# Turning the quantised h by DMA transposes instead of TensorE and ScalarE

## The edit

The transposes of h and ScalarE's two copies of them are left out. SyncE's queue issues, once for each of the two halves of a slot, a transposing DMA of 128 x 768 float16 (704 columns of h and the 64 that follow) from `parts` to `hT`. The products of y for tile k - 6, formerly k - 5 at the end of the step, follow the transposes of x. VectorE adds y after the scale instead of ahead of it, and waits for the DMA before it overwrites `parts`. The last 64 rows of the two halves are two products of 64 rows each, formerly one of 128. The tables of idle products are shorter.

```diff
--- before.py
+++ after.py
@@ -976,11 +976,11 @@
     XB, HB = D // QBLOCK, inter // QBLOCK
     B = HB + XB
     W = inter + D
-    HC = 2 * inter // P
-    HT_FIRST = 8
+    HSIDE = -(-inter // P)
+    HC = 2 * HSIDE
     whole = inter // P
     rest = inter - whole * P
-    assert 2 * rest == P
+    assert 2 * rest == P and HSIDE * P <= W
     BANK = banks.shape[2]
     edge = inter - BANK
 
@@ -1030,13 +1030,12 @@
     high, low = sb("high", [P, 2, B, 2], BF16), sb("low", [P, 2, B, 2], F16)
     parts = sb("parts", [P, 2, 2, W], F16)
     xT = sb("xT", [P, 2, 2 * DC, P], F16)
-    hT_two = (sb("hT", [P, HC, P], F16),
+    hT_two = (sb("hT", [P, HC, P], F16)[:],
               before.quantizer.magic[:, 0:HC * P // 2].bitcast(F16).rearrange("p (c t) -> p c t", t=P))
     silu = sb("silu", [P, 2, inter])
     both_ps = banks[:, 0:3].rearrange("p b c -> p (b c)")
     gate_ps, up_ps = both_ps[:, 0:inter], both_ps[:, 3 * BANK - inter:3 * BANK]
 
-    hT_ps = banks[:, 7].bitcast(F16).rearrange("p (c t) -> p c t", t=P)
     y_ps = banks[:, 6, 0:D]
 
     xT_s_ps = banks[:, 5]
...
@@ -1087,10 +1087,8 @@
         sem("scan_step"), sem("gated_ready"), sem("pair_done"), sem("pair_added"))
 
     PARTS_IDLE = {3: 8, 18: 12}
-    GATE_IDLE = {1: 18, 2: 7, 10: 6, 12: 12, 13: 9, 14: 10, 19: 4, 20: 34, 21: 26, 22: 4, 24: 9, 25: 12}
-    NORM_IDLE = {16: 12, 17: 5, 18: 2}
-    FIRST_H_IDLE = {16: 3, 17: 3, 18: 10, 35: 7, 36: 7, 37: 7}
-    LAST_H_IDLE = {16: 5, 17: 5, 18: 3, 35: 3, 36: 4, 37: 3}
+    GATE_IDLE = {1: 18, 2: 7, 3: 6, 20: 18, 21: 10}
+    NORM_IDLE = {16: 12, 17: 12, 18: 12}
 
     span = (-3, turns + Y_BEHIND - 1)
     CLEARED = 7
@@ -1153,11 +1151,31 @@
 
         return HALF - (u % 2)
 
+    def hT_wait(eng, n):
+
+        m = through(n) - 1
+        eng.wait_ge(hT_loaded[m % 2], 2 * 16 * (m // 2 + 1))
+
     def sync(sp):
-        for j in range(tiles // STORE):
-
-            sp.wait_ge(y_added, tiles + j * STORE + STORE)
-            sp.dma_start(out_view[j], x_res[:, j * STORE:(j + 1) * STORE, :]).then_inc(stored, 16)
+        def turn_h(n):
+            slot, m = n + H_BEHIND, through(n) - 1
+            wait_some(sp, y_done, m - 1)
+            for side in range(2):
+                sp.wait_ge(parts_ready, 2 * slots_through(slot) - 1 + side)
+                sp.dma_start_transpose(hT_two[m % 2][:, side * HSIDE:(side + 1) * HSIDE],
+                                       parts[:, slot % 2, side, 0:HSIDE * P]).then_inc(hT_loaded[m % 2], 16)
+
+        def store(n):
+            j, odd = divmod(tile_of(n), STORE)
+            if n >= tiles and odd == STORE - 1:
+                sp.wait_ge(y_added, tiles + j * STORE + STORE)
+                sp.dma_start(out_view[j], x_res[:, j * STORE:(j + 1) * STORE, :]).then_inc(stored, 16)
+
+        for k in range(span[0], span[1] + 1):
+            if live(k - H_BEHIND - 2):
+                turn_h(k - H_BEHIND - 2)
+            if live(k - Y_BEHIND):
+                store(k - Y_BEHIND)
         sp.wait_ge(stored, 16 * (tiles // STORE))
 
     def gpsimd(pool):
@@ -1218,18 +1236,6 @@
         return step
 
     def tensor(pe):
-        def transpose_h(n, first, last_chunk):
-
-            sides = parts[:, (n + H_BEHIND) % 2]
-            for c in range(first, min(last_chunk, 2 * whole)):
-                o, at = c // whole, c % whole * P
-                last = nc.tensor.transpose(hT_ps[:, c - first], sides[:, o, at:at + P], ident16[:])
-            if last_chunk == HC:
-                for o in range(2):
-                    last = nc.tensor.transpose(hT_ps[o * rest:(o + 1) * rest, HC - 1 - first], sides[:, o, whole * P:inter],
-                                               ident16[:])
-            last.then_inc(hT_done, 1)
-
         def transpose_x(n):
             sides = parts[:, n % 2]
             for c in range(2 * DC):
@@ -1245,7 +1251,7 @@
             return last
 
         def feed_forward(k):
-            x, h = k - 2, k - 5
+            x, h = k - 2, k - Y_BEHIND
             if x == 0:
 
                 pe.wait_ge(before.masked_ready, before.groups)
@@ -1253,16 +1259,22 @@
                 pe.wait_ge(before.quantizer.high_ready, before.quantizer.highs_through(before.quantizer.last))
                 pe.wait_ge(before.quantizer.low_ready, before.quantizer.lows_through(before.quantizer.last))
             idle_products(nc, zeros, idle_ps, PARTS_IDLE.get(x, 0))
-            if slot_live(x):
-                pe.wait_ge(parts_ready, slots_through(x))
             if live(x):
-
+                pe.wait_ge(parts_ready, 2 * slots_through(x))
                 wait_some(pe, xT_ready, through(x - 1))
                 wait_some(pe, s_normT_ready, heads_before(k))
                 transpose_x(x)
             if live(h):
-                wait_some(pe, hT_ready, 2 * through(h - 1))
-                transpose_h(h, 0, HT_FIRST)
+                hT_wait(pe, h)
+                wait_some(pe, y_added, through(h - 1))
+                hT = hT_two[(through(h) - 1) % 2]
+                passes = ([(hT[:, o * HSIDE + c], downT[:, c]) for o in range(2) for c in range(whole)]
+                          + [(hT[0:rest, o * HSIDE + whole], downT[0:rest, whole]) for o in range(2)]
+                          + [(hT[:, c], downT_low[:, c]) for c in range(whole)]
+                          + [(hT[0:rest, whole], downT_low[0:rest, whole])])
+                for j, (part, w) in enumerate(passes):
+                    last = nc.tensor.matmul(y_ps, part, w, start=j == 0, stop=j == len(passes) - 1)
+                last.then_inc(y_done, 1)
             if live(x):
 
                 if x == 1:
@@ -1276,27 +1288,10 @@
                 state_space_transpose(k)
                 project(x, gateT, gate_ps, BANK, inter)
                 project(x, upT, up_ps, 0, edge).then_inc(gate_done, 1)
+                project(x, upT, up_ps, edge, inter).then_inc(up_done, 1)
             else:
                 idle_products(nc, zeros, idle_ps, NORM_IDLE.get(x, 0))
                 state_space_transpose(k)
-            if live(h):
-                idle_products(nc, zeros, idle_ps, FIRST_H_IDLE.get(x, 0))
-                pe.wait_ge(hT_ready, 2 * through(h) - 1)
-                transpose_h(h, HT_FIRST, HC)
-            if live(x):
-                project(x, upT, up_ps, edge, inter).then_inc(up_done, 1)
-            if live(h):
-                idle_products(nc, zeros, idle_ps, LAST_H_IDLE.get(x, 0))
-                pe.wait_ge(hT_ready, 2 * through(h))
-                wait_some(pe, y_added, through(h - 1))
-                hT = hT_two[h % 2]
-                passes = ([(hT[:, o * whole + c], downT[:, c]) for o in range(2) for c in range(whole)]
-                          + [(hT[:, 2 * whole], downT[:, whole])]
-                          + [(hT[:, c], downT_low[:, c]) for c in range(whole)]
-                          + [(hT[0:rest, 2 * whole], downT_low[0:rest, whole])])
-                for j, (part, w) in enumerate(passes):
-                    last = nc.tensor.matmul(y_ps, part, w, start=j == 0, stop=j == len(passes) - 1)
-                last.then_inc(y_done, 1)
             state_space_project(k)
             state_space_pair(k + 1)
 
@@ -1350,11 +1345,6 @@
                 act.wait_ge(xT_done, through(n))
                 wait_some(act, up_done, through(n - 2))
                 nc.scalar.activation(xT[:, p], xT_ps[:, 0:2 * DC], ACT.Identity).then_inc(xT_ready, 1)
-            n = k - 5
-            if live(n):
-                act.wait_ge(hT_done, 2 * through(n) - 1)
-                wait_some(act, y_done, through(n - 2))
-                nc.scalar.activation(hT_two[n % 2][:, 0:HT_FIRST], hT_ps, ACT.Identity).then_inc(hT_ready, 1)
             if slot_live(k - 1):
                 act.wait_ge(t_ready, slots_through(k - 1))
                 wait_some(act, rounded, slots_through(k - 2))
@@ -1364,10 +1354,6 @@
             state_space_evict(k)
             if k + 3 < tiles:
                 row_sums(k + 3)
-            n = k - 5
-            if live(n):
-                act.wait_ge(hT_done, 2 * through(n))
-                nc.scalar.activation(hT_two[n % 2][:, HT_FIRST:HC], hT_ps[:, 0:HC - HT_FIRST], ACT.Identity).then_inc(hT_ready, 1)
             n = k + 2
             if live(n):
                 act.wait_ge(sum_ready, through(n))
...
@@ -1553,11 +1539,6 @@
                 wait_some(dve, split_ready, slots_through(k - 2))
                 nc.vector.tensor_reduce(scale[:, p, s], by_block(t[:, cols]), AX_X, ALU.max,
                                         apply_absolute_value=True).then_inc(peaks, 1)
-            n = k - Y_BEHIND
-            if live(n):
-                dve.wait_ge(y_done, through(n))
-                nc.vector.scalar_tensor_tensor(tile(n), y_ps, units[:, 2:3], tile(n),
-                                               ALU.mult, ALU.add).then_inc(y_added, 1)
             if k in SOFT_STEP:
                 u = SOFT_STEP.index(k)
                 dve.wait_ge(log_ready, u + 1)
@@ -1568,6 +1549,11 @@
```

(20 more changed lines are left out.)

## What the kernel has to compute

```python
    def fp4_quant_dequant(x):
        """Blockwise FP4 (E2M1) quantize + dequantize along the last dim."""
        xb = x.reshape(shape[:-1] + (shape[-1] // BLOCK, BLOCK))
        scale = jnp.max(jnp.abs(xb), axis=-1, keepdims=True) / 6.0
        ...
        q = _GRID[idx] * jnp.sign(xn) * scale
        return q.reshape(shape)

    def fp4_linear(x, w):
        xq = fp4_quant_dequant(x)
        wq = fp4_quant_dequant(w)
        return jnp.einsum('bsk,nk->bsn', xq, wq)
    gate = fp4_linear(x, w_gate)
    y = fp4_linear(x, w_up)
    h = jax.nn.silu(gate) * y
    return fp4_linear(h, w_down)
    ...
    x = x + _L0_attn_a_ref(_layernorm(x, axis=-1), ...)
    x = x + _L0_ffn_ref(_layernorm(x, axis=-1), ...)
    x = x + _L0_attn_b_ref(_layernorm(x, axis=-1), ...)
    x = x + _L0_ffn_ref(_layernorm(x, axis=-1), ...)
```

## The kernel as it stood

| | us |
|---|---|
| median of 3 runs (lowest, highest) | 456.08 (453.69, 456.46) |
| span of the profiled execution, slowest core | 446.2 |
| spans of the 8 cores | 443.0 to 446.4 |
| TensorE (PE) busy | 372.6 (84%) |
| VectorE (DVE) busy | 364.6 (82%) |
| ScalarE (ACT) busy | 277.7 (62%) |
| GpSimd (POOL) busy | 201.7 (45%) |
| idle products (L318), 250 of them | 33.1 |
| transposes of h, 128 columns wide (L1226), 320 of them | 28.4 |
| mean granted TensorE clock of the cores | 0.938 to 0.958 |

### Profiler output for the unedited kernel

The page is one execution under the profiler, slowest core; times in us unless marked ns, Lnnn a source line. Parts: engine busy times, 40 slices in busy tenths (PEclk is TensorE's granted clock), DMA queues, the critical chain, the costliest instruction groups (busy, mean ns, idle before and its releaser), DMA issues. The chain is left out here.

```text
span 446.2 us, 9272 instructions; the slowest of 8 cores (443.0 to 446.4 us)
## 1 busy us (share of the span) xinstructions
PE 372.6 (84%) x3339; PEld 249.1 (56%) x3339; DVE 364.6 (82%) x721; ACT 277.7 (62%) x602; POOL 201.7 (45%) x283
## 2 busy tenths in 40 slices
PE   0946787986566989999998999998798999999996
PEld 0532554745454556666655656656555666666664
DVE  1289889698868799999997997985899899999863
ACT  2322244454368678888889549768768867775541
POOL 3232426244335566877586423642235333553330
PEclk9967999799756899999999999999999999999999
DMA  5770000000000000000000000000000000000000
GB/s 112 172 224 2 0 3 1 3 1 3 2 0 0 2 1 1 1 2 0 3 1 1 1 1 1 1 1 1 1 1 2 24 25 3 24 25 25 24 26 24
DMA packets 9615, 8.33 MB, mean 19 GB/s; under 512 B 1873, under 2 KB 9314, under 8 KB 9570
## 3 DMA queue, kind: packets, MB, share of 16 engines
q1 hardware_dynamic: 9570, 7.74, 6.5%
HBM read 5.64 MB, written 2.10 MB: 17 GB/s over the span
## 5 line engine op out<-in xcount | busy, mean ns | idle before, releaser
L1181 POOL TENSOR_TENSOR f_t<-f_t,f_inverse 128x960 f32<-128x960 f32 (+2 forms) x38 | 60.5, 1592 | 85.9 <-DVE f_inverse L1611 85.7
L1243 PE MATMUL banks<-gateT,f_xT 128*128 128x192 f16 (+1 forms) x384 | 67.6, 322 | 13.1 <-ACT f_xT L1352 12.9
L1243 PE MATMUL banks<-upT,f_xT 128*128 128x512 f16 (+1 forms) x384 | 67.5, 315 | 0.0
L1243 PEld LDWEIGHTS banks<-gateT,f_xT 128*128 128x128 f16 x384 | 33.8, 100 | 41.4 <-ACT f_xT L1352 19.8
L1581 DVE SCALAR_TENSOR_TENSOR f_total<-f_magic,f_t 128x960 f32<-128x960 f32 (+2 forms) x38 | 39.3, 1034 | 19.7 <-ACT f_magic L1362 19.4
L1243 PEld LDWEIGHTS banks<-upT,f_xT 128*128 128x128 f16 x384 | 33.3, 99 | 16.9
L1554 DVE TENSOR_REDUCE f_scale<-f_t 128x60 f32<-128x960 f32 (+2 forms) x38 | 37.6, 990 | 4.1 <-ACT f_t L1393 1.5
L1596 DVE SCALAR_TENSOR_TENSOR f_on_grid<-f_magic,f_total 128x960 f16<-128x960 f32 (+2 forms) x38 | 37.9, 999 | 0.6
L1362 ACT ACTIVATE f_magic<-f_t 128x960 f32<-128x960 f32 (+2 forms) x38 | 33.2, 874 | 3.8 <-POOL f_t L1181 3.4
L1546 DVE SCALAR_TENSOR_TENSOR f_t<-banks,units,f_silu 128x704 f32<-128x704 f32 x32 | 28.1, 879 | 7.0 <-ACT f_silu L1381 6.9
L1352 ACT ACTIVATE f_xT<-banks 128x512 f16<-128x512 f16 x32 | 18.8, 589 | 23.1 <-PE banks L1237 23.0
(11 more groups left out here) (194 smaller groups left out, 910.7 us busy)
## 6 DMA issues: line engine op xcount, KB each, us to landing
x_res<-L_attn_a_x SPq DMA_DIRECT2D x4, 512.0 KB, 9.2
out<-x_res SPq DMA_DIRECT2D x8, 256.0 KB, 2.2
w_rows<-L_ffn_w_down SPq DMA_DIRECT2D x1, 704.0 KB, 12.4
w_rows<-L_ffn_w_gate SPq DMA_DIRECT2D x1, 640.0 KB, 11.9
w_rows<-L_ffn_w_up SPq DMA_DIRECT2D x1, 640.0 KB, 10.7
w_qkg<-L_attn_a_Wq SPq DMA_DIRECT2D x1, 128.0 KB, 3.8
w_qkg<-L_attn_a_Wk SPq DMA_DIRECT2D x1, 128.0 KB, 3.9
w_qkg<-L_attn_a_Wg SPq DMA_DIRECT2D x1, 128.0 KB, 3.9
```

The lines of the kernel that those rows point to most:

```text
L1181: nc.gpsimd.tensor_tensor(t, t, broadcast(inverse[:, blocks].unsqueeze(2), [P, count, QBLOCK]), ALU.mult).then_inc(t_ready, 1)
L1243: last = nc.tensor.matmul(out[:, first:end], xT[:, n % 2, c], w[:, side, wc, first:end], start=j == 0, stop=j == len(passes) - 1)
```

## Timing with the edit

Change in run time: +2.2%.

The change made the kernel slower: 466.01 us (median of 4 runs, 462.7 to 468.36) against 456.27 us for the kernel before, a ratio of 1.022 with a 95% interval of 1.017 to 1.028. Measured again on a second chip, on which the kernel before took 450.63 us, the changed kernel took 462.21 us: a ratio of 1.029 (1.022 to 1.035). The ratios leave out runs in which the cores of one die were slower at a lower clock, so they differ a little from the quotients of the medians, and for the same reason the last line of that table is taken over cores 0 to 3 alone.

The account below looks back on a forecast made before the run. The prediction took VectorE's closed loop of 7.07 us to bound the plain step, and summed 456 - 3 (plain steps) - 2 (idle products) + 2 (gap and end) to about 453 us, range 442 to 472.

Parts of the forecast that it names:

- the way to the slow side that it named first: Plain steps: two transposing transfers take 9 us, step 9 instead of 7.1, kernel about 485 us; slower by over 1%: 0.32.
- Plain steps: Steps without state-space work: the eviction of h goes, VectorE's loop gains 0.1 us over 32 steps, about -3 us.
- The transfers: Each step: two transposing transfers of 196 KB take 4 to 6 us, below the step of 7.1 us.
- Idle products taken out: Steps where TensorE is the last to finish: taking out idle products gives -2 us.
- The gap and the end: Between the two layers and at the program's end: no step to hide the transfers in, +2 us.

## Looking back

### Why the prediction was wrong

It forecast 453 us; the kernel took 466.01, beside 456.27 before, and on a second chip 462.21 beside 450.63, a ratio of 1.029. The runs named below were made on that chip or on a third, where the kernel before took 449.6; their ratios are against the kernel before on the same chip. The range of 442 to 472 us held the time, but not for its reason: the way to the slow side that it named first, transfers of 9 us, did not come. The pipeline's slots, 0 to 37, are used to name stretches of the program: 14 to 24 is the gap between the two layers.

**Plain steps, forecast at -3 us: right in mechanism, too large in size.** VectorE's loop from reciprocal to reciprocal was said to hold the step and to give back 0.1 us. It went from 7.07 to 7.02 us, half of that. The second layer's slots 24 to 37 became 0.9 us shorter on the second chip and 1.6 in the first profile; the first layer's slots 0 to 14 were 1.1 us longer in the one and 0.2 shorter in the other, less than the 2 us or more by which the cores of one profile differ there. TensorE, said to be relieved of about 1 us a step, now waits 0.66 us in each plain step of the second layer for VectorE's parts, and the step does not follow; that was right too.

**The transfers, 4 to 6 us for two: right.** Two are issued within 2.5 us and each lands 2.9 us after its issue, so about 4.2 us in all, inside a step of 7.0. The feared case of 9 us did not come. With transposes by DMA, y's products at their old place and the old tables, the kernel took 448.08 us against 449.6. The Trainium skill, in "VectorE: DVE Perf Modes", section "The three transpose paths", gives 1309 ns for a 128 x 128 block of bf16 by DMA; twelve such blocks one after another would take 15.7 us, an estimate from that figure. The runs differ, with about 4.2 us for the twelve of float16, and they decide.

**Idle products taken out, forecast at -2 us: wrong in sign.** They were taken for time lost in steps in which TensorE finishes last. With y's products at the old place, putting the old tables back brought 450.08 down to 448.08 us; with the late order it brought the ratio from 1.029 to 1.022, with intervals that overlap. Shorter tables cost 2 to 3 us here.

**The gap and the end, forecast at +2 us: the step that failed.** It priced only the latency of the transfers and put the move of y's products, and VectorE's wait for them, at nothing without a reason. The gap alone lost about 9.5 us (slots 14 to 24: 93.7 to 103.2 us, with an equal start), the end 3.1 us (13.7 to 16.8). The cause of the outcome is where y's products were put, not how h is turned. Before, they ended TensorE's step, and the addition in VectorE's next step found y finished. Now they stand in the same step as the addition, behind the state-space projection and pair of the step before and behind the transposes of x, which wait for VectorE. In plain steps VectorE has work for that time. In the gap it has not: in the first profile it waited 5.78 us for one y and 23.3 us over the program (24.7 on the second chip), where the kernel before waited only once, 4.6 us at the end. With y's products alone moved back to the end of the step, the ratio fell from 1.029 to 1.001, VectorE's wait for y to 7.9 us and slots 14 to 24 to 95.4 us; with the old tables in both kernels, the same move took the ratio from 1.022 to 0.997. Each of these pairs compares two chips, each kernel against the kernel before on its own.

The end's 3 us is not the order's: it stays with y's products put back (16.9 us). The timelines show its two parts, first in the kernel before, then in the changed kernel (start, us, engine, line, operation, idle before and releaser; the first row of each writes the last parts):

```profile
437.61 0.52 DVE L1605 TENSOR_TENSOR f_parts<-f_on_grid,f_low 128x704 f16<-128x704 f16 x1
...
440.97 1.37 PE L1298 MATMUL banks<-downT,f_hT 128*128 128x256 f16 x11 [0.16 <-ACT f_hT L1370]
...
442.18 0.92 PE L1298 MATMUL banks<-downT_low,f_hT 128*128 128x256 f16 x6
...
443.14 0.48 DVE L1559 SCALAR_TENSOR_TENSOR x_res<-banks,units,x_res 128x256 f32<-128x256 f32 x1 [4.62 <-PE banks L1298]
```

```profile
454.79 0.52 DVE L1592 TENSOR_TENSOR f_parts<-f_on_grid,f_low 128x704 f16<-128x704 f16 x1
454.94 2.50 SPq L1165 DMA_TRANSPOSE w_magic<-f_parts  x2
...
459.18 2.85 PE L1276 MATMUL banks<-downT,w_magic 128*128 128x256 f16 x12 [1.19 <-DMA w_magic<-f_parts]
...
461.96 0.77 PEld L1276 LDWEIGHTS banks<-downT_low,w_magic 128*128 128x128 f16 x5 [0.41 <-issue]
461.96 1.35 PE L1276 MATMUL banks<-downT_low,w_magic 128*128 128x256 f16 x6
...
463.35 0.48 DVE L1555 SCALAR_TENSOR_TENSOR x_res<-banks,units,x_res 128x256 f32<-128x256 f32 x1 [4.84 <-PE banks L1276]
```

The last parts are written by 455.3; y's products start at 459.18, 3.9 us later, where the kernel before needed 2.8 us through TensorE and ScalarE. Then they take 4.1 us instead of 2.1, for the most part at the lower of TensorE's clock levels, 1.2 GHz (a granted clock of 0.54 in 459.2 to 463.2 us, 1.00 in the kernel before), after waits with little work. This second part comes with the idle products taken out at the end. With the old tables and y's products put back, the last products of y ran at a clock of 1.00 in 2.5 us and the end took 15.9 us; with nothing but the shorter tables the kernel before took 16.1 us at its end instead of 13.7, and its last products of y 3.8 us, at a clock of 0.57.

Most of the gap's loss is the order itself and not the low clock that came with it. With the old tables of idle products the late order lost 7.3 us in slots 14 to 24 (100.8 against 93.5), with a clock of 0.94 in that part of core 0; in the step where the changed kernel waited 5.78 us for y, it waited 4.27 us although y ran at the full clock. What stays open is why the shorter tables alone cost the kernel before 2.3% (459.88 against 449.6 us) and the kernels with DMA transposes only 0.4 to 0.7 points. A run of the kernel before with y's products late took 493.36 us, but it is no clean copy of the order: there they also pushed back the transposes of h, and the plain steps went from 7.07 to 8.56 us.

### What to carry to other kernels

When a consumer engine runs in order, ask of each product not only whether it fits into the step but what stands before it on the producer in the step of its consumer; check that in the thinnest stretch (a gap, a start, an end), not in the full one. When a change bundles a new mechanism with a new order, price the two apart: here the mechanism was free or slightly good, and the order cost 2.4 to 2.7 points of a loss of 2.9%. Freed time on an engine that does not set the step was worth nothing by itself here: ScalarE's busy time fell by 41 us and the plain step by 0.05.

### What the runs showed of the hardware

Transposing DMAs of 128 x 768 float16 from SBUF to SBUF, issued back to back on SyncE's queue, took 1.2 to 1.3 us each in the queue and landed in 2.9 us (2.7 to 4.6), with eight cores at it.

TensorE's granted clock stood at 0.81 for 28 to 72 us at a stretch, depending on the core, in the first profile of the changed kernel, none of it after about 195 us, while the profiles of the kernel before and of all six experiments had only 1.0 and 0.5. The Trainium skill, in "TensorE: Matmul & The Clock Gate", section "Part 1: The HAM clock gate", tells of such a level of 13/16 as a limit on a die's current; the granted clock of 0.81 agrees with it in size, and no run here shows its cause. The same program showed it in one profile and not in the other, and the attention part was about 6 us longer with it (142.0 against 136.2 us).
